# Attention on one Trainium2 core: value products in 64x32 tiles, row sums from the exponentials, and two value blocks between the low parts of an even and an odd pair

### Which function is being tuned?

```python
scores_K = jnp.einsum('bhqd,bhkd->bhqk', Q, K)
scores_E = rel_to_abs(jnp.einsum('bhqd,rhd->bhqr', Q, E))
att = jax.nn.softmax((scores_K + scores_E) / np.sqrt(dh), axis=-1)
O = jnp.einsum('bhqk,bhkd->bhqd', att, V)
```

### What does the change do?

- The value products use 64x32 tiles: the values of two groups of sequences stand in 64 rows and in two halves of 32 columns, with zeros elsewhere, in place of 32 rows with 16 value columns and 16 constant columns. A block has 8 products in place of 16.
- The row sums come from the exponential instructions (`accum_out`) and stay in SBUF, in two buffers; VectorE inverts a head's sums in place and one transfer stores them. The trip of the sums through DRAM is gone.
- The products of a chunk go to one of two buffers in PSUM, and `o_acc` and its DRAM layout hold half the width; one transfer stores a head in place of four.
- Two value blocks go ahead of each odd pair, none ahead of an even one. In an odd pair the low part comes first and waits for both exponentials of the pair two before; its strips come last, and the strips of the next even pair follow them.
- The projection stage scales the values by 1/WS, GpSimd clears all of `vq`, and the last stage reads the new layout, with its queue's loop written out.

```diff
@@ -302,7 +302,7 @@
                     last_.then_inc(qkhi_ready, 1)
                 for j in range(2):
                     act.wait_ge(v_ready, 2 * b + j + 1)
-                    nc.scalar.copy(v_sb[:, par, 2 * j:2 * j + 2], v_ps[:, j]).then_inc(v_stored, 1)
+                    nc.scalar.mul(v_sb[:, par, 2 * j:2 * j + 2], v_ps[:, j], 1.0 / WS).then_inc(v_stored, 1)
                     if j == 0:
                         act.wait_ge(qkhi_ready, 2 * KD * (b + 1))
                         for hl, m in by_scalar_last if last_one else by_scalar:
@@ -357,8 +357,8 @@
         @block.gpsimd
         def _(pool):
             nc.gpsimd.memset(half[:, :], -0.5).then_inc(half_set, 1)
-            nc.gpsimd.memset(keep["vq"][0][:, :, :, DH:], WS)
-            nc.gpsimd.memset(keep["vq"][1][:, :, :, :], WS)
+            for hp in (0, 1):
+                nc.gpsimd.memset(keep["vq"][hp][:, :, :, :], 0.0)
             nc.gpsimd.memset(keep["probs"][:, 1], 1.0)
             nc.gpsimd.memset(keep["o_acc"][:, :, :, :], 1.0)
             pool.wait_ge(half_set, 1)
@@ -579,7 +579,7 @@
     PAIRS = CH // 2
     KB = 32
     NC = T // KB
-    LAG = 3
+    LAG = 2
     FILL_A, FILL_B = 8, 22
     q_rep, q_shift, k_rep, head_in = keep["q_rep"], keep["q_shift"], keep["k_rep"], keep["head_in"]
     e_shift, e_in = keep["e_shift"], keep["e_in"]
@@ -590,10 +590,10 @@
     neg_max = sb("neg_max", [P, 2, 2], f32)
     shift = sb("shift", [P, 2, 2], f32)
     pt = [sb(f"pt{i}", [P, CH, T], f32) for i in (0, 1)]
-    head_sums = sb("head_sums", [P, B * T // P], f32)
+    sums = sb("sums", [P, 2, S], f32)
 
     s_ps = pb("s_ps", [P, 2, 2, T], f32)
-    o_ps = pb("o_ps", [P, G, T], f32)
+    o_ps = pb("o_ps", [P, NCH, G // 2, T], f32)
 
     v_in = [sem("v_in0"), sem("v_in1")]
     stat_ready = sem("stat_ready")
...
@@ -622,65 +622,44 @@
 
                 for g in range(G):
                     src = scr["v"][g * BG:(g + 1) * BG, :, bass.ds(h * DH, DH)]
-                    sp.dma_start(vq[hp][KB * g:KB * g + KB, :, :, 0:DH],
+                    side = slice(g % 2 * DH, g % 2 * DH + DH)
+                    sp.dma_start(vq[hp][KB * g:KB * g + KB, :, :, side],
                                  src.rearrange("b (c a) d -> a b c d", a=KB)).then_inc(v_in[hp], 16)
 
             def store_out(h):
-                for b in range(BG):
-                    dst = scr["o"][bass.ds(h, 1), :, b::BG, :].rearrange("o m g i -> (o m) g i")
-                    sp.dma_start(dst, o_acc[32 * b:32 * b + DH].rearrange("m g r s -> m g (r s)")).then_inc(o_stored, 16)
-
-            def packed(ap, h):
-                return ap[bass.ds(h, 1)].rearrange("o b (c i) -> (o b c) i", i=B * T // P)
-
-            def store_sums(h):
-                dst = scr["sums"][bass.ds(h, 1)].rearrange("o (g b) i -> (o b) g i", b=BG)
-                sp.dma_start(dst, o_acc[DH::32].rearrange("b g r s -> b g (r s)")).then_inc(sums_out, 16)
-
-            def load_sums(h):
-
-                sp.wait_ge(sums_out, 16 * (h + 1))
-                sp.wait_ge(inv_stored, 16 * (h + 1))
-                alone(sp, passage_sp)
-                sp.dma_start(head_sums[:, :], packed(scr["sums"], h)).then_inc(sums_in, 16)
-
-            def store_inv(h):
+                dst = scr["o"][bass.ds(h, 1)].rearrange("o p g i -> (o p) (g i)")
+                sp.dma_start(dst, o_acc[:, :, :, :].rearrange("p g r s -> p (g r s)")).then_inc(o_stored, 16)
+
+            def store_inv(h, hp):
                 sp.wait_ge(inv_ready, h + 1)
                 alone(sp, passage_sp)
-                sp.dma_start(packed(scr["inv"], h), head_sums[:, :]).then_inc(inv_stored, 16)
-
-            sp.sem_inc(inv_stored, 16)
-            sp.sem_inc(sums_in, 16)
-            sp.sem_inc(o_stored, 16 * G)
+                dst = scr["inv"][bass.ds(h, 1)].rearrange("o b (r s) -> (o b r) s", r=R)
+                sp.dma_start(dst, sums[:, hp]).then_inc(inv_stored[hp], 16)
+
+            sp.sem_inc(o_stored, 16)
             load_head(sp, scr, keep, 1, 1)
             load_values(0, 0)
             with sp.Fori(0, H // 2 - 1) as hh:
                 for hp in (0, 1):
                     h = 2 * hh + hp
                     sp.wait_ge(o_ready, NCH * h + 3)
-                    store_sums(h)
                     store_out(h)
                     load_values(h + 1, 1 - hp)
-                    load_sums(h)
                     sp.wait_ge(s_ready, HP * (h + 1) + 4)
                     load_head(sp, scr, keep, h + 2, hp)
                     load_positions(sp, scr, e_shift[hp], h + 2, e_in[hp])
-                    store_inv(h)
+                    store_inv(h, hp)
             for h in (H - 2, H - 1):
                 sp.wait_ge(o_ready, NCH * h + 3)
-                store_sums(h)
                 store_out(h)
                 if h == H - 2:
                     load_values(h + 1, 1)
-                load_sums(h)
-                store_inv(h)
+                store_inv(h, h % 2)
             sp.wait_ge(o_ready, NCH * H + 3)
-            store_sums(H)
             store_out(H)
-            load_sums(H)
-            store_inv(H)
-            sp.wait_ge(inv_stored, 16 * (H + 2))
-            sp.wait_ge(o_stored, 16 * G * (H + 2))
+            for hp in (0, 1):
+                sp.wait_ge(inv_stored[hp], 16 * (H // 2))
+            sp.wait_ge(o_stored, 16 * (H + 2))
 
         @block.gpsimd
         def _(pool):
@@ -721,7 +700,7 @@
                 .then_inc(fill_ready, 1)
             act.wait_ge(fill_ready, FILLS)
 
-            def exps(k, pp):
+            def exps(k, pp, hp, step):
 
                 act.wait_ge(neg_ready, k + 1)
                 nc.scalar.mul(shift[:, pp], neg_max[:, pp], SOFT).then_inc(shift_ready, 1)
@@ -729,13 +708,14 @@
                 act.wait_ge(shift_ready, k + 1)
                 for u in (0, 1):
                     nc.scalar.activation(probs[:, pp, u * T:(u + 1) * T], s_ps[:, pp, u], ACT.Exp,
-                                         bias=shift[:, pp, u:u + 1], scale=SOFT).then_inc(exp_done, 1)
+                                         bias=shift[:, pp, u:u + 1], scale=SOFT,
+                                         accum_out=sums[:, hp, step + u:step + u + 1]).then_inc(exp_done, 1)
 
             def out_pv(n, cp):
 
                 act.wait_ge(pv_done, n + 1)
                 nc.scalar.copy(o_acc[:, :, :, cp * CH:cp * CH + CH],
-                               o_ps[:, :, 0:CH * R].rearrange("p g (s r) -> p g r s", r=R)).then_inc(o_ready, 1)
+                               o_ps[:, cp, :, 0:CH * R].rearrange("p g (s r) -> p g r s", r=R)).then_inc(o_ready, 1)
 
             for hh in range(H // 2):
                 for hp in (0, 1):
@@ -743,12 +723,12 @@
                         for i in range(PAIRS):
                             if i == 1:
                                 if cp == 0:
-                                    act.wait_ge(o_stored, 16 * G * (hh * 2 + hp + 1))
-                                    act.wait_ge(sums_in, 16 * (hh * 2 + hp + 1))
+                                    act.wait_ge(o_stored, 16 * (hh * 2 + hp + 1))
                                 out_pv(hh * (2 * NCH) + (hp * NCH + cp), cp)
-                            exps(hh * (2 * HP) + (hp * HP + cp * PAIRS + i), i % 2)
-            act.wait_ge(o_stored, 16 * G * (H + 1))
-            act.wait_ge(sums_in, 16 * (H + 1))
+                            if hh and cp == 0 and i == 0:
+                                act.wait_ge(inv_stored[hp], 16 * hh)
+                            exps(hh * (2 * HP) + (hp * HP + cp * PAIRS + i), i % 2, hp, cp * CH + 2 * i)
+            act.wait_ge(o_stored, 16 * (H + 1))
             for cp in range(NCH):
                 out_pv(LAST + cp, cp)
 
@@ -756,7 +736,7 @@
         def _(dve):
             dve.sem_inc(t_done, 1)
             nc.vector.memset(pt[0][:, :, (NC - LAG) * KB:], 1.0).then_inc(fill_ready, 1)
-            nc.vector.memset(o_ps[:, :, 0:CH * R], 0.0).then_inc(fill_ready, 1)
+            nc.vector.memset(o_ps[:, 0, :, 0:CH * R], 0.0).then_inc(fill_ready, 1)
             nc.vector.memset(pt[1][:, 0:FILL_A, :], 1.0).then_inc(fill_ready, 1)
             dve.wait_ge(fill_ready, FILLS)
 
@@ -770,6 +750,10 @@
                 dve.wait_ge(exp_done, 2 * k + 6)
                 nc.vector.transpose(pt[buf][:, at:at + 2, :].rearrange("p u j -> p (u j)"), probs[:, pp])\
                     .then_inc(t_done, 1)
+
+            def invert(hp):
+
+                nc.vector.reciprocal(sums[:, hp], sums[:, hp]).then_inc(inv_ready, 1)
 
             for hh in range(H // 2):
                 for hp in (0, 1):
@@ -784,11 +768,10 @@
                                 turn(k - 1, 1 - i % 2, cp, 2 * (i - 1))
                             else:
                                 turn(k - 1, 1, 1 - cp, CH - 2)
-                    dve.wait_ge(sums_in, 16 * (hh * 2 + hp + 2))
-                    nc.vector.reciprocal(head_sums[:, :], head_sums[:, :]).then_inc(inv_ready, 1)
+                                if cp == 0 and hh + hp:
```

(105 more changed lines are left out.)

### What did one profiled run look like?

How to read it: one execution, slowest core, us unless ns; L and a number is a source line. 1 busy time by engine, 2 the same in 40 slices (tenths; PEclk the granted TensorE clock), 3 DMA queues, 4 the chain that set the end, 5 groups by cost and what they waited for, 6 DMA issues and landing times. The chain is left out here.

```text
span 2186.7 us, 95889 instructions
## 1 busy us (share of the span) xinstructions
PE 2092.9 (96%) x41952; PEld 1002.2 (46%) x41968; DVE 1712.1 (78%) x2219; ACT 1108.8 (51%) x2095; POOL 1028.4 (47%) x1339
## 2 busy tenths in 40 slices
PE   7996999999999999999999999999997499999998
PEld 4563333333333333333333333333333266666665
DVE  5684888888888888888888888888884577777775
ACT  3564555555555555555555555555553244444444
POOL 2233666666666666666666666666662000000000
PEclk9998999999999999999999999999999699999999
DMA  5778121232212322123221232212100522322221
GB/s 157 221 245 184 24 48 24 48 60 32 48 24 48 60 30 49 24 48 56 35 49 24 48 53 38 49 24 48 25 14 15 143 72 81 81 81 80 82 87 32
DMA packets 313355, 141.48 MB, mean 65 GB/s; under 512 B 213892, under 2 KB 298500, under 8 KB 312884
## 3 DMA queue, kind: packets, MB, share of 16 engines
q1 hardware_dynamic: 295548, 118.34, 26.2%
q10 hardware_dynamic: 17464, 17.81, 2.6%
HBM read 91.44 MB, written 44.66 MB: 62 GB/s over the span
## 5 line engine op out<-in xcount | busy, mean ns | idle before, releaser
L799 PE MATMUL s_ps<-e_shift,stat_e 128*32 128x512 f16 x12288 | 848.8, 382 | 0.0
L765 DVE TENSOR_REDUCE neg_max<-s_ps 128x2 f32<-128x1024 f32 x512 | 627.1, 1225 | 242.1 <-PE s_ps L815 241.5
L699 POOL TENSOR_TENSOR stat_k<-q_rep,mask_b 128x128 f16<-128x128 f16 x1024 | 479.1, 499 | 507.6 <-PE s_ps L815 506.3
L731 ACT ACTIVATE probs<-s_ps,shift 128x512 f32<-128x512 f32 x1024 | 647.5, 683 | 48.6 <-ACT shift L727 1.5
L771 DVE STREAM_TRANSPOSE pt<-probs 128x1024 f32<-128x1024 f32 x513 | 633.2, 1234 | 0.0
L703 POOL TENSOR_TENSOR stat_e<-q_shift,mask_r 128x1024 f16<-128x1024 f16 x256 | 484.6, 1893 | 0.0
L799 PEld LDWEIGHTS s_ps<-e_shift,stat_e 128*32 128x32 f16 x12288 | 281.4, 96 | 435.4 <-issue 197.5
L831 PE MATMUL o_ps<-pt,vq 32*32 32x256 f32 x16992 | 392.3, 386 | 24.4 <-DVE pt L760 20.2
L727 ACT ACTIVATE shift<-neg_max 128x2 f32<-128x2 f32 x512 | 104.3, 204 | 612.3 <-DVE neg_max L765 612.3
L799 PE MATMUL s_ps<-k_rep,stat_k 128*32 128x512 f16 x4096 | 398.3, 379 | 0.0
L1068 POOL TENSOR_TENSOR rstd<-vare,half 128x4 f32<-128x4 f32 x16 | 16.1, 1006 | 428.2 <-DVE vare L1110 428.2
(11 more groups left out here) (156 smaller groups left out, 1854.9 us busy)
## 6 DMA issues: line engine op xcount, KB each, us to landing
k_rep<-qk_scratch SPq DMA_DIRECT2D x60, 256.0 KB, 5.0
qk_scratch<-qk SPq DMA_DIRECT2D x95, 128.0 KB
x_in<-in_x SPq DMA_DIRECT2D x19, 512.0 KB, 5.8
o_scratch<-o_acc SPq DMA_DIRECT2D x68, 128.0 KB, 3.7
vq<-v_scratch SPq DMA_DIRECT2D x64, 128.0 KB, 4.5
inv<-inv_scratch SPq DMA_DIRECT2D x32, 256.0 KB
pv<-o_scratch SPq DMA_DIRECT2D x32, 256.0 KB
out_x<-y SPq DMA_DIRECT2D x16, 512.0 KB, 3.1
```

The lines of the kernel that those rows point to most:

```text
L699: last_ = nc.gpsimd.tensor_tensor(stat_k[:, slot, u], q, m, ALU.mult)
L731: nc.scalar.activation(probs[:, pp, u * T:(u + 1) * T], s_ps[:, pp, u], ACT.Exp, bias=shift[:, pp, u:u + 1], scale=SOFT).then_inc(exp_done, 1)
L765: nc.vector.tensor_reduce(neg_max[:, pp], s_ps[:, pp], AX.X, ALU.max, negate=True)\
L799: last_ = nc.tensor.matmul(s_ps[32 * g:32 * g + 32, half, u], stat(g), moving(g), start=start, stop=stop, skip_group_check=True)
```

### What were the times without the change?

| what | value |
|---|---|
| time, median of 3 runs (lowest to highest) | 2189.99 us (2188.19 to 2190.32) |
| the profiled execution: its own time, its span in the trace | 2188.55 us, 2186.7 us |
| TensorE (PE): busy, share of the span | 2092.9 us, 96% |
| VectorE (DVE) | 1712.1 us, 78% |
| ScalarE (ACT) | 1108.8 us, 51% |
| GpSimd (POOL) | 1028.4 us, 47% |
| VectorE, row maximum of a pair (x512) | 1225 ns each |
| VectorE, transpose of a pair (x513) | 1234 ns each |
| ScalarE, exponential of a step (x1024) | 683 ns each |
| TensorE's granted clock in the stretch 240 to 1600 us | 1.00 of full speed |

### What was predicted before the run?

The prediction took the loop through the exponentials as the bound, 5.16 us plus accumulating, about 5.3 us per two pairs, above TensorE's 5.18; 100 us saved there and 12 us at the stage's end gave 2,078 us, between 2,035 and 2,125.

### What happened to the run time?

The kernel now needs 4.3% less time.

| | before | after |
|---|---|---|
| time, median of 4 runs (lowest to highest) | 2189.62 us (2188.19 to 2190.32) | 2095.48 us (2088.77 to 2102.87) |
| ratio, 95% interval | | 0.957 (0.9535 to 0.961) |
| span of the profiled execution | 2186.7 us | 2090.3 us |
| two pairs of score steps | 5.69 us | 5.36 us |

The account below looks back on a forecast made before the run.

Parts of the forecast that it names:

- what TensorE needs for two pairs: Attention loop after the change: strips, low parts and two value blocks on TensorE sum to 5.18 us against 5.69.
- a loop through the exponentials: Attention loop: odd pair's last strips, both exponentials, next odd low part, strips again; 5.16 us plus twice the accumulating cost.
- 12 us less at the end of the stage: End of attention: no round trip of the sums, half the copy, shorter last value blocks; 12 us saved in all.
- TensorE sets the pace of 2.85 us per pair: Attention stage before the change: TensorE sets 2.85 us per pair; VectorE waits for scores and exponentials end well before need.
- The step from the even low part to the values: TensorE in the attention loop: from the even pair's low part to its values, 0.34 us.
- The two value blocks: TensorE between even and odd low parts: about 0.45 us each, estimated between half and all of the 0.66.
- the price of accumulating: ScalarE exponentials: whatever accumulating the row sums costs, counted twice on top of 5.16 us; 5.3 us expected.
- the 100 forecast: Attention loop: two pairs at 5.3 us save 0.39 us x 256 = 100 us.
- The danger named: Exponentials: accumulating adds 0.35 us to each, the loop takes 5.86 us per two pairs, and the time is about 2,221 us.

### Why was the prediction right, and what it did not see?

The change makes the kernel 94 us faster, 2095.5 us after 2189.6, inside the range of 2035 to 2125 us that was forecast around 2078. The forecast added up what TensorE needs for two pairs and, beside it, a loop through the exponentials, took the longer of the two, 5.3 us in place of 5.69, and 12 us less at the end of the stage.

**The main cause.** The gain comes from the value products in 64x32 tiles, with what goes with them (row sums from ScalarE, two product buffers, the shorter end of the stage), and not from the new order of TensorE, which takes a part of it back: two value blocks between the low parts of an even and an odd pair, and the odd pair's low part ahead of its strips. With the old order put back, and all else of the change kept, the kernel took 2060.1 us, 129 us less than before. With the new order alone on the old tiles it took 2186.2 us, 0.2% less than before with an interval that reaches zero. So the order costs the changed kernel 35 us. The traces account for the 129 us of the run with the old order put back: the step from a pair's low part to its values falls from 0.34 to 0.23 us and that from the values to the next strips from 0.66 to 0.54, 118 us over 512 pairs (the loop as a whole: 1462.4 to 1340.4 us); the end of the attention stage is 11 us shorter; the last stage, which loads another layout, is some 4 us longer (491.8 to 495.5 us). Tiles and sums were not tried apart: the constant columns that gave the sums had to make room for the second group's values. The second product buffer was not tried by itself either, but the trace before shows no wait of TensorE for the copy that frees the first.

**Why the order costs time.** In the new order an odd pair ends with its strips, and the next odd pair's low part, which comes first, wants both exponentials of the one before. That closes a loop: last strips, row maximum, shift, two exponentials with their accumulator reads, low part, seven rounds of strips, and the last strips again, 5.36 us for two pairs. In the kernel after, the odd low part starts 0.05 us after the second accumulator read has ended. Three runs bear it out. Without accumulation two pairs took 5.17 us and the kernel 45 us less; with the exponentials cut to a quarter of their columns as well, 4.99 us and 50 us less again, though TensorE did the same work; and with the odd pair's low part moved back behind its strips the wait was gone, two pairs took 5.23 us, and the kernel took 2060.7 us, 35 us less. The first two of these leave the row sums out, and the second three quarters of each exponential too: they measure the wait and are no kernels to use. The new order by itself is thus the better one for TensorE, 4.99 us against 5.22, but the wait of 0.37 us (5.36 less 4.99) costs more than the 0.23 that it brings: 0.14 us x 256 = 36 us.

**Step by step.**
- That TensorE sets the pace of 2.85 us per pair before the change, and the exponentials end well ahead of need: right. With the old order kept, value blocks that took TensorE 118 us less made the loop 122 us shorter, and on those tiles accumulating moved nothing (2059.8 us without, 2060.1 with).
- That TensorE alone would need 5.18 us for two pairs after the change: too much, without consequence since the loop is longer. The run with short exponentials shows 4.99. The step from the even low part to the values was put at 0.34 us, as before; it is 0.23, hardly more than one round of 0.22, since the tile shape no longer changes there. The two value blocks, put at 0.45 us each, take 0.43; the rest is some hundredths in the strips.
- That the loop through the exponentials gives 5.16 us and the price of accumulating on top: right, and it is this that binds. Without accumulation it took 5.17. The two exponentials with their reads end 1.45 us after the first one's start, where two plain ones took 1.27, so accumulating added 0.18 us; with that the sum is 5.34 us, and 5.36 was measured. The forecast took 5.3 without a price for accumulating from any row, a guess that came out near. In the traces the attention loop fell by 88 us in place of the 100 forecast, which is most of the miss of 17 us.
- That the end of the stage saves 12 us: 11.2 in the two traces.
- That the last stage stays as it is, which the forecast took without saying so: it took 4.2 us more, 496.0 after 491.8.
- What was not seen: with a TensorE sum and a loop both near 5.2 us, the forecast did not ask what the old order would have taken on the new tiles. It counted the new order as part of the gain, and it is a loss of 35 us.
- The danger named, 0.35 us for each accumulation, did not come; each added about 0.09 us to the end of its pair of exponentials, though the read takes 0.196 us on its own row: on the rows it starts at 1011.12, before its exponential has ended at 1011.23.

**The cost of a change of tile shape.** From the last strips to a low part it is 0.32 us, from one round of strips to the next 0.22; so the change costs 0.10 us. From a 64x32 low part to 64x32 values there is none, although the type changes from float16 to float32. The Trainium skill, TensorEngine Tiling (Array Packing), section Key Properties, says that a change of tiling mode, not just of tile, drains TensorE; the rows of this case agree in that the change costs 0.10 us and staying with a shape nothing, but the drain itself is in no row.

**Idle time that hides.** In the page of the kernel after, the low part's matmul row puts 44.7 us of waiting down to the exponentials, while the run that takes the wait away entirely is 95 us faster. In the run without accumulation the matmul row shows almost none (1.1 us), and yet shorter exponentials saved 50 us more. The rows of the weight loads err the other way: they put 167.5 us and 121.5 us down to the exponentials in these two, but 209.4 us too in the old order without accumulation, where the exponentials cost nothing: there it is the gap of 0.41 us ahead of the strips, which with accumulation is put down to "issue". What tells them apart is the start against the need: 0.05 us after the end of what it needs in the first two, 0.67 us after in the third. The Trainium skill, Perfetto Trace Analysis, section Tensor Engine Instruction (MATMUL, LD_WEIGHTS), says that the end of a TensorE instruction is estimated from its size and not observed. The rows agree: the value blocks' row lasts 1.05 us from 1013.66 in the run with no wait, yet the low part behind it starts at 1014.52, 0.86 us later.

Not settled: why two blocks in 32x32 tiles take 1.43 us, of which a change of tile shape is about 0.10, where two in 64x32 tiles take 0.86, with 256 columns in each product in both. The runs show the durations and that the products are twice as many, not the mechanism.

### What carries over to other kernels?

When work on a busy engine is put in another order, go round every loop that a buffer closes, and ask which result the first instruction of each piece now needs: moving the piece that needs both halves of a result to the front can cost more than the change of tile shape that it saves. Try the order and the tiles apart; a change that wins as a whole can hold a part that loses (here 129 us won and 35 us lost, so that the kernel to keep is the changed one with the old order, 2060.1 us). And for a wait on TensorE, compare the start with the end of what it needs, rather than trust the idle time on the rows of the matmuls or of the weight loads.

### What did the runs show of the hardware that was not expected?

- An exponential with `accum_out` is followed by an instruction of its own, which reads the accumulator in 0.196 us (1024 of them, 200.7 us of ScalarE); in the kernel after, TensorE's odd low part started 0.05 us after the end of the second read, not of the exponential.
- Two value blocks back to back, up to the low part behind them, took 0.86 us in 64x32 tiles (16 float32 matmul records each) and 1.43 us in 32x32 tiles (32 records each, and a change of tile shape). A single block with its change to strips took 0.54 and 0.66 us: there the difference is small.
- An exponential over 128 columns took half the time of one over 512 columns: two ended in 0.63 us, where two over 512 took 1.27.
